# Neighborhood attention: the values' windows in DRAM laid out by row, column and block in place of block, row and column

### What is the reference?

```
q, k, v = split(x @ w_qkv + b_qkv)            # (B, H, W, NH, HD), 4 heads of 32
k_nb = k[:, idx_h][:, :, :, idx_w]            # the 7x7 keys around each query, clamped at the border
v_nb = v[:, idx_h][:, :, :, idx_w]
attn = softmax(einsum('bhwnd,bhpwqnd->bnhwpq', q, k_nb) + bias)     # over 49 keys
out  = einsum('bnhwpq,bhpwqnd->bhwnd', attn, v_nb).reshape(B, H, W, C)
x = x + out @ w_proj + b_proj
```

### What was edited?

`v_windows` is laid out by row, column and block in place of block, row and column. The values that one key has in the eight blocks lie side by side, 8 x 528 bytes. The main load of a strip reads 128 runs of 4224 bytes in place of 1024 of 528. A window, one copy of 128 runs of 7392 bytes, becomes eight copies (one for each block) of 224 runs of 528 bytes each. The zeros of the border are written to the new places, in as many transfers and runs as before. The wait of the strips counts eight times as many copies.

```diff
-        v_windows = nc.dram_tensor("v_windows", (B, NB, HP, KC * VC), f32, kind="Internal").ap()
+        v_windows = nc.dram_tensor("v_windows", (B, HP, KC, NB * VC), f32, kind="Internal").ap()
...
-                wins = v_windows[b, 0, ds(r * (2 * GR) + (PAD - b * H), 1), :]
-                sp.dma_start(bass.AP(wins.tensor, wins.offset,
-                                     [[HP * KC * VC, NB], [KC * VC, 2 * GR], [1, KC * VC]]),
-                             bass.AP(rows.tensor, rows.offset,
-                                     [[QC * VC, NB], [WP * VC, 2 * GR], [1, KC * VC]]))\
-                    .then_inc(v_windowed[b], 16)
+                wins = v_windows[b, ds(r * (2 * GR) + (PAD - b * H), 1), 0, :]
+                for j in range(NB):
+                    sp.dma_start(bass.AP(wins.tensor, wins.offset + j * VC,
+                                         [[KC * NB * VC, 2 * GR], [NB * VC, KC], [1, VC]]),
+                                 bass.AP(rows.tensor, rows.offset + j * (QC * VC),
+                                         [[WP * VC, 2 * GR], [VC, KC], [1, VC]]))\
+                        .then_inc(v_windowed[b], 16)
...
-                                edge = v_windows[b, 0, r, :]
+                                edge = v_windows[b, r, 0, :]
                                 n = PAD * VC
-                                sp.dma_start(bass.AP(edge.tensor, edge.offset,
-                                                     [[HP * KC * VC, NB], [n, KC], [1, n]]),
+                                sp.dma_start(bass.AP(edge.tensor, edge.offset, [[n, KC * NB], [1, n]]),
                                              zeros[0:NB * KC, :]).then_inc(v_border_set, 16)
...
-                            win = v_windows[b, 0, r * QR, :]
+                            win = v_windows[b, r * QR, 0, :]
                             sp.dma_start(v_main[:, s], bass.AP(win.tensor, win.offset,
-                                                               [[VC, 128], [HP * KC * VC, NB], [1, VC]]))\
+                                                               [[NB * VC, 128], [1, NB * VC]]))\
                                 .then_inc(v_in[s], 16)
                             for h in range(NH):
                                 sp.dma_start(v_rest[h * REST + NEW:(h + 1) * REST, s, :, h * HC:(h + 1) * HC],
-                                             bass.AP(win.tensor, win.offset + MAIN * VC + h * HC,
-                                                     [[VC, REST - NEW], [HP * KC * VC, NB], [1, HC]]))\
+                                             bass.AP(win.tensor, win.offset + MAIN * (NB * VC) + h * HC,
+                                                     [[NB * VC, REST - NEW], [VC, NB], [1, HC]]))\
                                     .then_inc(v_in[s], 16)
...
-                                sp.wait_ge(v_windowed[n // SB], 16 * GP)
+                                sp.wait_ge(v_windowed[n // SB], 16 * GP * NB)
```

### Where does the old version spend its time?

The page is one execution under the profiler, slowest core; times in us unless marked ns, Lnnn a source line. Parts: engine busy times, 40 slices in busy tenths (PEclk is TensorE's granted clock), DMA queues, the critical chain, the costliest instruction groups (busy, mean ns, idle before and its releaser), DMA issues. The chain is left out here.

```text
span 510.4 us, 18268 instructions
## 1 busy us (share of the span) xinstructions
PE 418.6 (82%) x6737; PEld 329.7 (65%) x6737; DVE 318.3 (62%) x1369; ACT 305.0 (60%) x710; POOL 118.7 (23%) x189
## 2 busy tenths in 40 slices
PE   5498865678988798898756899999997599799954
PEld 3354533557777687687654788888886344699932
DVE  3754543535877787787664577777777667124445
ACT  4622112745776777686735776677663389477766
POOL 4097520031222222222200442343242000000000
PEclk9889898778999999999987999999999689799958
DMA  8566766785756575765500000000000000000029
GB/s 257 147 170 158 213 176 224 217 214 138 167 128 159 144 169 126 182 149 141 120 1 1 1 3 0 0 1 1 0 0 1 0 1 1 1 0 0 0 74 258
DMA packets 91927, 47.75 MB, mean 94 GB/s; under 512 B 22290, under 2 KB 90706, under 8 KB 91858
## 3 DMA queue, kind: packets, MB, share of 16 engines
q1 hardware_dynamic: 90546, 46.17, 34.7%
q0 software_dynamic: 1312, 0.63, 0.7%
HBM read 36.91 MB, written 17.21 MB: 106 GB/s over the span
## 5 line engine op out<-in xcount | busy, mean ns | idle before, releaser
L794 ACT ACTIVATE probs<-probs,negmax 128x140 f32<-128x140 f32 x256 | 83.9, 399 | 37.4 <-DVE negmax L735 37.4
L735 DVE CUSTOM_DVE_ANT_0 probs<-ps_s,bias_tab 128x140 f32<-128x140 f32 x256 | 59.5, 298 | 12.4 <-PE ps_s L646 12.4
L593 POOL COPY probs_rest<-probs 128x80 f32<-128x80 f32 x64 | 16.1, 254 | 135.6 <-ACT probs L794 135.6
L646 PE MATMUL ps_s<-k_map,q_map 32*32 32x140 f32 x2048 | 40.3, 307 | 5.9 <-PEq L375 2.4
L670 PE MATMUL ps_o<-v_main,main_t 124*32 124x33 f32 x2048 | 33.8, 198 | 10.3 <-issue 10.3
L743 DVE COPY main_t<-ps_key 124x512 f32<-124x512 f32 x32 | 22.1, 692 | 28.6 <-PE ps_key L688 28.2
L919 POOL TENSOR_SCALAR expo<-expo 128x512 f32<-128x512 f32 x15 | 22.3, 1487 | 75.4 <-ACT relu L1031 75.4
L670 PEld LDWEIGHTS ps_o<-v_main,main_t 124*32 124x32 f32 x2048 | 32.4, 112 | 11.5 <-issue 11.2
L448 ACT ACTIVATE q_map<-ps_q,bqk_n 128x512 f32 x16 | 11.0, 687 | 46.2 <-PE ps_q L423 46.2
L1331 PE MATMUL ps_r<-z_t,wn_t 128*128 (+1 forms) x176 | 36.0, 288 | 1.5 <-DVE warm L1379 1.4
L688 PE MATMUL ps_key<-ident,probs 128*124 128x128 f32 x256 | 35.5, 284 | 1.0 <-issue 1.0
(11 more groups left out here) (174 smaller groups left out, 1058.5 us busy)
## 6 DMA issues: line engine op xcount, KB each, us to landing
v_main<-v_windows SPq DMA_DIRECT2D x32, 528.0 KB, 4.0
v_windows<-v_map SPq DMA_DIRECT2D x8, 924.0 KB
v_map<-v_tok SPq DMA_DIRECT2D x32, 132.0 KB, 4.0
x_stage<-in_x SPq DMA_DIRECT2D x16, 256.0 KB, 4.6
res<-in_x SPq DMA_DIRECT2D x16, 256.0 KB, 3.8
out<-y_out SPq DMA_DIRECT2D x16, 256.0 KB, 2.7
v_rest<-v_windows SPq DMA_DIRECT2D x128, 16.5 KB, 3.3
v_windows<-zeros SPq DMA_DIRECT2D x4, 173.2 KB
```

The costliest lines, as they stand in the source:

```text
L646: last = nc.tensor.matmul(ps_s[h][j * Q:(j + 1) * Q, g * KEYS:(g + 1) * KEYS], q_map[hd, at, n * QR:(n + 1) * QR, :].rearrange("p r c -> p ...
L735: nc.vector.tensor_tensor_reduce(out=probs[:, n % 2, g, h, :], in0=ps_s[h][:, g * KEYS:(g + 1) * KEYS], in1=bias_tab[:, rows, g, h, :], sc ...
L794: nc.scalar.activation(probs[:, n % 2, g, h, :], probs[:, n % 2, g, h, :], ACT.Exp, bias=negmax[:, n % 2, g, h:h + 1], scale=-1.0)\
```

### How long did it take before?

| | before |
|---|---|
| time, median of 3 runs | 512.26 us (511.03 to 516.25) |
| profiled execution, time | 512.17 us |
| profiled execution, span | 510.4 us |
| PE busy | 418.6 us (82%) |
| DVE busy | 318.3 us (62%) |
| ACT busy | 305.0 us (60%) |
| DMA | 91927 packets, 47.75 MB, queue q1 34.7% of 16 engines' span |
| granted TensorE clock, mean | 0.927 |

### What happened to the run time?

The kernel now needs 4.0% more time.

The changed kernel took 533.62 us (median of 4 runs, 533.54 to 534.2), beside 513.11 us of the kernel before (4 runs). The ratio is 1.0397, with a 95% interval of 1.0340 to 1.0453: 20.5 us slower. The profiled execution took 534.2 us, its span is 532.4 us.

What follows compares the result with a forecast made beforehand. SyncE's queue was taken to bound the first stage, through eight copies a window: 512 + 18 (later last store) + 1 (eighth window) - 4 (strips) = 527 us, range 514 to 540, with 0.80 on slower by over 1%.

Steps and rivals of the forecast that it cites:

- The queue becomes the bound: First stage: eight copies a window make SyncE's queue need 9.3 us a loop turn, where it now takes about 7.2.
- The end of the last stores: First stage: 30 us of stores plus 39 us of windows from 37.7 end near 107 us, not 88.4: about 18 us.
- The eighth window: Between the loads of strips 0 and 1: some 5 us more issue, mostly hidden by three buffers, counted as 1 us.
- The strips give 4 us back: Strips: main load of 128 longer runs, off the path; less traffic may shorten TensorE's idle time and crowded start, 4 us.
- The way to the other side: First stage: small-run copies issue in 0.4 us, 7 x 2.5 us more fit queue waits, strips gain 4 us: 508 us.

### Why was the prediction right, and which step was wrong?

**Main cause.** The change is slower because a window of values is issued as eight copies in place of one, all in SyncE's queue, and this queue then bounds the first stage. Cutting the windows into eight copies alone, with the old layout and its long runs, made the kernel 2.4% slower (531.58 us, interval 1.0203 to 1.0284) and moved the first strip from 91.3 to 109.1 us; the whole change has it at 111.4 us. (The 2.4% are 13 us, less than the first strip moved: the kernel before took 518.42 us beside these runs, and the trace with 91.3 us is of a shorter execution, 512.17 us.) With half of the copies of the changed kernel issued by ScalarE's queue, the same bytes and runs otherwise, the first strip came at 95.8 us; that kernel stayed 1.3% slower than the one before (524.7 us), as its strips were long, 167.5 us. With four copies of two blocks, the 16 rows outside, it came at 90.0 us; the kernel before had it at 91.3 and 88.9 us in two traces.

**The queue becomes the bound: right.** The prediction gave 9.3 us of queue a turn, against 7.2 before. In the changed kernel the turns from one batch of stores to the next, with one window each, were 11.0, 11.0, 8.3 and 10.8 us, and the queue's wait for VectorE's values fell from 18.2 to 5.4 us.

**The end of the last stores: predicted 107 us, measured 108.85 us, and this is in part luck.** The sum was eight batches of stores (30 us) and seven windows (39 us) from 37.7 us on. But 37.7 us is where the second batch starts, so only seven were left, about 26 us; added up rightly it gives about 103 us, 14.4 us later than before in place of 18. The windows cost more than was put down. One issue was taken as 0.65 to 0.75 us from the one large copy (750 ns). The small copy's issue has a median of 598 ns, but single ones take up to 1547 ns and the register work between issues comes on top: the seven windows held the queue for 44.3 us, 5.2 to 7.1 us each, where 5.2 to 6 us were predicted. The gaps between a window and the stores, some tenths of a us each and about 5 us in all, were put at nothing. The seven batches of stores took 21.9 us. The batch too many and the store's length, taken too long, made up for most of this.

**The eighth window, counted as 1 us.** With the windows cut into eight in the old layout the strips took 162.5 us, inside the 157.9 to 163.8 us of three traces with the old loads and one or four copies. So no larger cost shows.

**The strips give 4 us back: wrong, and the step that failed.** The prediction counted the lighter main load as a gain because the DMA engines would be less busy, and put the small loads at nothing. The engines were less busy (0.55 of the time from the first to the last strip, in place of 0.66), but the strips became 4.2 us longer (165.2 against 161.0 us), and 6.6 in a second profile. With the windows written as before and only the strips' loads new, two measurements gave ratios of 1.0030 (0.9994 to 1.0066) and 1.0082 (1.0044 to 1.0119), with 170.1 and 170.8 us of strips. With only the main load new and the small loads as before the ratio was 0.9874 (0.9801 to 0.9947), with 164.8 us of strips, where the kernel before had 163.8 us on the same chip. By these ratios the lighter main load may have given the predicted gain after all, but one further run of the kernel before took 510.47 us, less than the 512.69 us with the new main load, so that stays open.

This points to the small loads read from the new layout, by about 5 to 6 us of strips. It is not shown: traces of the same old loads on one chip differ by as much (157.9 and 163.8 us), the kernels compared ran on different chips, and no run has the new small loads with the old main load. What is seen beside it: their issue went from 432 to 599 ns, yet SyncE still waits for TensorE in the strips (29.7 us in all, before 46.3), and the views show none of TensorE's products waiting for a late load with the new small loads (with the old ones 0.7 to 1.2 us, once, in some traces). TensorE's idle time in the strips that the profile puts down to nothing was 20.5 to 25.6 us in the five traces with the new small loads and 18.7 to 20.3 us in five with the old ones. How the loads would bring that about stays open. The granted clock does not order the traces: its mean over the strips was 0.95 of full speed in the kernel before (161.0 us of strips) and also with half of the copies on ScalarE's queue (167.5 us), and 0.92 with only the main load new (164.8 us).

**The way to the other side, eight issues that fit into the queue's waits: did not come, but half of it holds.** It took 0.4 us for an issue; the copies took 0.6 us, and 0.65 to 0.9 us with the register work. Eight did not fit, four did. Four copies of two blocks, mostly 2.5 to 3.4 us in the queue, cost nothing against one copy: 510.41 us, ratio 0.9882 (0.9806 to 0.9959). Whether they are faster is less sure, as the kernel before once took 510.47 us on that chip.

**A copy's outer dimension mattered far more than its issues.** The prediction weighed issues only. Four copies with the two blocks outside and the 16 rows inside took 619.8 us; the same copies with the rows outside 510.41 us. In the first stage of the slow one the DMA engines ran at 75 GB/s with a share of 0.24, and stores landed 8.4 us after their issue; in the fast one it was 215 GB/s, 0.80 and 3.1 us. The Trainium skill, page "DMA: Bandwidth & Descriptors", section "Why a DMA increments its semaphore by 16 and not by 1", says that a copy uses the largest number of engines up to 16 that divides the slowest dimension of both its sides; by that rule the slow copies ran on two engines, the fast ones on 16, and the one copy of the kernel before, eight blocks outside, on 8. The measured times and shares agree with it; which engines took part was not read. It fits too that stores, queued behind the windows, landed in 4.0 us in the kernel before, 3.1 us with four copies by rows and 2.7 us after the change. So the eight copies of the change, each with 16 rows outside, seem to have had their good side, and it did not outweigh the queue.

**Short runs of 528 bytes in the windows: nearly free.** Split with long runs, first strip at 109.1 us; split with short runs, 111.4 us.

The Trainium skill, page "DMA: Bandwidth & Descriptors", section "Issuing engines are not separate DMA queues", says that starting transfers on several engines saves only the issue time of their sequencers, which it calls usually small beside the transfer. The first half agrees: half of the copies on ScalarE's queue gave 15.6 us of the first stage back. For one copy the second agrees as well, 598 ns of issue and 2.9 us to landing, but the issues of one queue add up: eight copies held it for 5.2 to 7.1 us.

### What carries over to other kernels?

Before one transfer is cut into many, sum the queue's time in one turn of the loop: issues times their length with the register work between them, against the turn. Here four issues that fitted into the queue's waits cost nothing, and eight, which did not, moved the first strip by 18 to 20 us, with the same bytes. Try a dimension with many entries (here 16 rows) outside in both sides of a copy: between two orders of the same four copies it was worth 109 us, more than any other choice tried here. A layout that makes the large load better must be checked for every small load that reads the same buffer.

### What did the runs show of the hardware?

- Exchanging the two outer dimensions of one and the same copy, 2 x 16 runs of 7392 bytes against 16 x 2, moved the kernel from 619.8 to 510.41 us, and the landing of the stores behind it from 8.4 to 3.1 us.
- An issue's length did not follow its bytes: 598 ns for a copy of 115.5 KB in short runs and 572 ns in long ones, 598 ns for 231 KB with the 16 rows outside, 750 ns for 924 KB with the eight blocks outside. The border's zeros went from 680 to 438 ns when their side in DRAM changed from eight outer pieces to 112.
- Small loads of 16.5 KB with unchanged runs of 132 bytes took 599 ns to issue in place of 432 ns when only the steps of their source changed.
